# The layer norm in front of the FFN computed by ScalarE, three tiles ahead, instead of by VectorE

**Profile.** The page is one execution under the profiler, slowest core; times in us unless marked ns, Lnnn a source line. Parts: engine busy times, 40 slices in busy tenths (PEclk is TensorE's granted clock), DMA queues, the critical chain, the costliest instruction groups (busy, mean ns, idle before and its releaser), DMA issues. The chain is left out here.

```text
span 1191.3 us, 22408 instructions
## 1 busy us (share of the span) xinstructions
PE 1105.5 (93%) x7786; PEld 638.6 (54%) x7786; DVE 1030.8 (87%) x1771; ACT 414.6 (35%) x651; POOL 428.9 (36%) x500
## 2 busy tenths in 40 slices
PE   5899999999999988789998998999899999989997
PEld 4777777777777644344444444444444444444453
DVE  6888888888888769999999999999999999999973
ACT  5455555555555532121222212122221212222121
POOL 5466666666666522321222132122213212221211
PEclk8999999999999999999999999999999999999999
DMA  6111111111111001211221221122122112212210
GB/s 207 37 37 53 35 53 35 53 37 53 35 53 35 9 1 26 50 42 50 62 55 42 60 65 42 48 64 55 42 58 67 42 48 63 57 42 57 61 51 27
DMA packets 41713, 59.90 MB, mean 50 GB/s; under 512 B 10044, under 2 KB 28093, under 8 KB 41687
## 3 DMA queue, kind: packets, MB, share of 16 engines
q1 hardware_dynamic: 41253, 59.53, 17.6%
q10 hardware_dynamic: 434, 0.01, 0.0%
HBM read 21.62 MB, written 8.39 MB: 25 GB/s over the span
## 5 line engine op out<-in xcount | busy, mean ns | idle before, releaser
L1056 POOL TENSOR_TENSOR h_q<-h_neg,h_nscale 128x768 f32<-128x768 f32 x64 | 101.9, 1592 | 388.3 <-DVE h_neg L1213 388.3
L1372 PE MATMUL down_ps<-Fh,hTh 128*128 128x512 f16 x352 | 134.2, 381 | 49.5 <-DVE hTl L1247 46.2
L1338 PE MATMUL up_ps<-Fh,zTh 128*128 128x512 f16 (+1 forms) x384 | 139.4, 363 | 7.2 <-DVE h L1190 7.2
L1097 ACT ACTIVATE h_abs<-h_x 128x768 f32<-128x768 f32 x64 | 47.3, 783 | 274.5 <-DVE h_x L1201 274.5
L1338 PE MATMUL gate_ps<-Fh,zTh 128*128 128x512 f16 (+1 forms) x384 | 138.8, 361 | 2.6 <-PEq L139 1.1
L1338 PE MATMUL up_ps<-Fh,zTl 128*128 128x512 f16 (+1 forms) x384 | 139.4, 363 | 0.0
L1338 PE MATMUL up_ps<-Fl,zTh 128*128 128x512 f16 (+1 forms) x384 | 139.4, 363 | 0.0
L1338 PE MATMUL gate_ps<-Fh,zTl 128*128 128x512 f16 (+1 forms) x384 | 138.8, 361 | 0.0
L1338 PE MATMUL gate_ps<-Fl,zTh 128*128 128x512 f16 (+1 forms) x384 | 138.8, 361 | 0.0
L1372 PE MATMUL down_ps<-Fh,hTl 128*128 128x512 f16 x352 | 134.2, 381 | 0.0
L1372 PE MATMUL down_ps<-Fl,hTh 128*128 128x512 f16 x352 | 134.0, 381 | 0.0
(11 more groups left out here) (186 smaller groups left out, 2795.9 us busy)
## 6 DMA issues: line engine op xcount, KB each, us to landing
landed<-turned SPq DMA_DIRECT2D x464, 60.0 KB, 2.0
w_raw<-in_units SPq DMA_DIRECT2D x33, 256.0 KB, 2.8
X<-in_x SPq DMA_DIRECT2D x32, 256.0 KB, 2.7
out_x<-X SPq DMA_DIRECT2D x32, 256.0 KB, 2.1
X<-in_Wk SPq DMA_DIRECT2D x2, 512.0 KB, 6.9
X<-in_Wq SPq DMA_DIRECT2D x2, 512.0 KB, 9.1
X<-in_Wv SPq DMA_DIRECT2D x1, 1024.0 KB, 9.6
X<-in_Wo SPq DMA_DIRECT2D x1, 1024.0 KB, 10.7
```

What stands on the lines that cost most here:

```text
L1056: nc.gpsimd.tensor_tensor(blocks(h_q[:, halves[i]]), blocks(h_neg[:, halves[i]]), block_scalars(h_nscale[:, half_blocks[i]], half_blocks[i ...
L1097: nc.scalar.activation(h_abs[:, halves[i]], h_x[:, halves[i]], ACT.Abs, scale=STEP).then_inc(S["h_abs"], 1)
L1338: last = nc.tensor.matmul(dst[:, 0:width(c)].rearrange("p (u n) -> p u n", n=P), x[:, a, at], w[:, units + first:units + first + count, k, :],
L1372: last = nc.tensor.matmul(down_ps[:], x[:, a, at], K[y][:, w], start=(i == 0 and n == 0), stop=(i == NT - 1 and n == 2))
```

**Starting point.**

- median time: 1192.48 us (1192.36 to 1192.52, 3 runs)
- span of the profiled execution: 1191.3 us
- TensorE (PE) busy: 1105.5 us, 93%
- VectorE (DVE) busy: 1030.8 us, 87%
- ScalarE (ACT) busy: 414.6 us, 35%
- GpSimd (POOL) busy: 428.9 us, 36%
- TensorE waiting ahead of the first down product of a tile: 49.5 us, 46.2 of them for hTl of VectorE
- VectorE waiting for rstd of GpSimd, 440 to 1180 us: 28.7 us, 30 times
- granted TensorE clock, 440 to 1180 us: 1.00

**Reference program.**

```python
def _layernorm(x, axis=-1, eps=1e-05):
    m = jnp.mean(x, axis=axis, keepdims=True)
    v = jnp.var(x, axis=axis, keepdims=True)
    return (x - m) / jnp.sqrt(v + eps)
...
def fp4_quant_dequant(x):          # blocks of 16
    scale = jnp.maximum(jnp.max(jnp.abs(xb), axis=-1, keepdims=True) / 6.0, 1e-12)
    xn = xb / scale
    idx = jnp.searchsorted(_MID, jnp.abs(xn))
    q = _GRID[idx] * jnp.sign(xn) * scale
...
gate = fp4_linear(x, w_gate)       # 512 -> 1408
y = fp4_linear(x, w_up)            # 512 -> 1408
h = jax.nn.silu(gate) * y
return fp4_linear(h, w_down)       # 1408 -> 512
...
x = x + jnp.tanh(g_xattn[0]) * xattn(_layernorm(x), ctx, mask, Wq, Wk, Wv, Wo)
x = x + jnp.tanh(g_ffn[0]) * ffn(_layernorm(x), w_gate, w_up, w_down)
```

**Patch.** The statistics of VectorE (bn_stats, bn_aggr) and its normalisation leave. ScalarE copies the tile to `row` with a running sum, GpSimd turns that into minus the mean, ScalarE squares the centred row with a running sum, GpSimd makes variance, rstd and shift in four operations, and ScalarE applies scale and shift to give z. This is done for tile t + 3 in step t, where VectorE did it for tile t + 2. The quantisation of z stays two tiles ahead. In the queues of ScalarE and GpSimd two pairs of steps at the end are written out, where one was, as the three last steps differ.

```diff
--- before.py
+++ after.py
@@ -63,14 +63,16 @@
 EPS = 1e-5
 
 
-def over_tiles(eng, emit, emit_last=None):
+def over_tiles(eng, emit, emit_last=None, tail=1):
 
     def pair(j):
         emit(2 * j, 0, j)
         emit(2 * j + 1, 1, j)
 
     pair(0)
-    with eng.Fori(1, PAIRS - 1) as j:
+    with eng.Fori(1, PAIRS - tail) as j:
+        pair(j)
+    for j in range(PAIRS - tail, PAIRS - 1):
         pair(j)
     emit(TILES - 2, 0, PAIRS - 1)
     if emit_last:
@@ -942,7 +944,10 @@
         ident, X = K["ident"], K["X"]
         Fh4, Fl4 = (K[n][:].rearrange("p (u c n) -> p u c n", c=KC, n=P) for n in ("Fh", "Fl"))
 
-        stats, moments, var_eps, rstd = sb("f_stats", [P, 2, 6]), sb("f_moments", [P, 2, 2]), sb("f_var_eps", [P, 2]), sb("f_rstd", [P, 2])
+        x_sum, neg_mean, square_sum, var, var_eps, rstd, shift = (sb("f_" + n, [P, 2]) for n in (
+            "x_sum", "neg_mean", "square_sum", "var", "var_eps", "rstd", "shift"))
+        share, minus_share = sb("share", [P, 1]), sb("minus_share", [P, 1])
+        row, squares = sb("row", [P, D]), sb("squares", [P, D], BF16)
         z, z_x, z_abs, z_neg, z_q = (sb(n, [P, D]) for n in ("z", "z_x", "z_abs", "z_neg", "z_q"))
         z_amax, z_scale, z_inv, z_nscale = (sb(n, [P, WBLK]) for n in ("z_amax", "z_scale", "z_inv", "z_nscale"))
         zTh, zTl = K["zTh"], K["zTl"]
...
@@ -1032,11 +1037,19 @@
 
         @block.gpsimd
         def _(pool):
+            def ln_mean(t, a):
+                pool.wait_ge(S["x_sum"], t)
+                nc.gpsimd.tensor_tensor(neg_mean[:, a:a + 1], x_sum[:, a:a + 1], minus_share[:], ALU.mult).then_inc(S["neg_mean"], 1)
+
             def ln_rstd(t, a):
-                pool.wait_ge(S["moments"], t)
-                nc.gpsimd.tensor_tensor(var_eps[:, a:a + 1], moments[:, a, 1:2], K["eps"][:], ALU.add).then_inc(S["eps_added"], 1)
+                pool.wait_ge(S["square_sum"], t)
+                nc.gpsimd.tensor_tensor(var[:, a:a + 1], square_sum[:, a:a + 1], share[:], ALU.mult).then_inc(S["var"], 1)
+                pool.wait_ge(S["var"], t)
+                nc.gpsimd.tensor_tensor(var_eps[:, a:a + 1], var[:, a:a + 1], K["eps"][:], ALU.add).then_inc(S["eps_added"], 1)
                 pool.wait_ge(S["eps_added"], t)
                 nc.gpsimd.tensor_tensor(rstd[:, a:a + 1], var_eps[:, a:a + 1], K["neg_half"][:], ALU.pow).then_inc(S["rstd"], 1)
+                pool.wait_ge(S["rstd"], t)
+                nc.gpsimd.tensor_tensor(shift[:, a:a + 1], neg_mean[:, a:a + 1], rstd[:, a:a + 1], ALU.mult).then_inc(S["shift"], 1)
 
             def z_quantise(t):
                 pool.wait_ge(S["z_neg"], t)
@@ -1057,20 +1070,42 @@
                                         block_scalars(h_nscale[:, half_blocks[i]], half_blocks[i].stop - half_blocks[i].start),
                                         ALU.mult).then_inc(S["h_q"], 1)
 
+            nc.gpsimd.memset(share[:], 1.0 / D).then_inc(S["share"], 1)
+            nc.gpsimd.memset(minus_share[:], -1.0 / D).then_inc(S["share"], 1)
+            pool.wait_ge(S["share"], 2)
+            ln_mean(1, 1)
             ln_rstd(1, 1)
+            ln_mean(2, 0)
+            ln_rstd(2, 0)
             z_quantise(1)
 
             def step(t, a, j):
+                if ahead(t, 3):
+                    ln_mean(t + 3, 1 - a)
+                    ln_rstd(t + 3, 1 - a)
                 if ahead(t, 2):
-                    ln_rstd(t + 2, a)
                     z_quantise(t + 2)
                 h_quantise(t, 0)
                 h_quantise(t, 1)
 
-            over_tiles(pool, step)
+            over_tiles(pool, step, tail=2)
 
         @block.scalar
         def _(act):
+            def ln_sum(t, a):
+                wait_past(act, S["z"], t - 1)
+                nc.scalar.activation(row[:], tile(t), ACT.Copy, accum_out=x_sum[:, a:a + 1]).then_inc(S["x_sum"], 1)
+
+            def ln_square(t, a):
+                act.wait_ge(S["neg_mean"], t)
+                nc.scalar.activation(squares[:], row[:], ACT.Square, bias=neg_mean[:, a:a + 1],
+                                     accum_out=square_sum[:, a:a + 1]).then_inc(S["square_sum"], 1)
+
+            def ln_apply(t, a):
+                act.wait_ge(S["shift"], t)
+                wait_past(act, S["z_x"], t - 1)
+                nc.scalar.activation(z[:], row[:], ACT.Identity, bias=shift[:, a:a + 1], scale=rstd[:, a:a + 1]).then_inc(S["z"], 1)
+
             def z_magnitude(t):
                 act.wait_ge(S["z_x"], t)
                 wait_past(act, S["z_neg"], t - 1)
@@ -1106,12 +1141,22 @@
                 act.wait_ge(S["down"], t - 1)
                 nc.scalar.activation(hTh[:, t % 2, cols(c)], late_ps[c][:, 0:width(c)], ACT.Copy).then_inc(S["late_hi"], 1)
 
+            ln_sum(1, 1)
+            ln_square(1, 1)
+            ln_apply(1, 1)
             z_magnitude(1)
+            ln_sum(2, 0)
+            ln_square(2, 0)
+            ln_apply(2, 0)
 
             def step(t, a, j):
                 gate(t, a, 0)
+                if ahead(t, 3):
+                    ln_sum(t + 3, 1 - a)
                 if ahead(t, 2):
                     z_magnitude(t + 2)
+                if ahead(t, 3):
+                    ln_square(t + 3, 1 - a)
                 if ahead(t, 1) and not is_tile(t, 0):
                     z_high(t + 1, 1 - a)
                 if past(t, 2):
@@ -1122,27 +1167,18 @@
                 if is_tile(t, TILES - 1):
                     for c in range(NC):
                         late_high(LATE, c)
+                if ahead(t, 3):
+                    ln_apply(t + 3, 1 - a)
                 gate(t, a, 2)
                 h_magnitude(t, 0)
                 h_magnitude(t, 1)
 
-            over_tiles(act, step)
+            over_tiles(act, step, tail=2)
             for c in range(NC):
                 late_high(TILES - 1, c)
 
         @block.vector
         def _(dve):
-            def ln_stats(t, a):
-                nc.vector.bn_stats(stats[:, a, :], tile(t)).then_inc(S["stats"], 1)
-
-            def ln_moments(a):
-                nc.vector.bn_aggr(moments[:, a, :], stats[:, a, :]).then_inc(S["moments"], 1)
-
-            def ln_apply(t, a):
-                dve.wait_ge(S["rstd"], t)
-                nc.vector.tensor_scalar(z[:], tile(t), moments[:, a, 0:1], rstd[:, a:a + 1],
-                                        ALU.subtract, ALU.mult).then_inc(S["z"], 1)
-
             def z_block_max(t):
                 dve.wait_ge(S["z"], t)
                 nc.vector.tensor_reduce(z_amax[:], blocks(z[:]), AX.X, ALU.max, apply_absolute_value=True).then_inc(S["z_amax"], 1)
@@ -1263,10 +1299,6 @@
                 nc.vector.scalar_tensor_tensor(out=tile(t), in0=down_ps[:], scalar=out_factor[:], in1=tile(t),
                                                op0=ALU.mult, op1=ALU.add).then_inc(S["out"], 1)
 
-            ln_stats(1, 1)
-            dve.wait_ge(S["stats"], 1)
-            ln_moments(1)
-            ln_apply(1, 1)
             z_block_max(1)
             z_block_scale(1)
             z_block_inverse(1)
@@ -1275,14 +1307,9 @@
 
             def step(t, a, j):
                 more = ahead(t, 2)
-                if more:
-                    ln_stats(t + 2, a)
-                    dve.wait_ge(S["stats"], t + 2)
                 if past(t, 2):
                     scale_out(t - 2, a)
                 if more:
-                    ln_moments(a)
-                    ln_apply(t + 2, a)
                     z_block_max(t + 2)
                     z_block_scale(t + 2)
                     z_block_inverse(t + 2)
```

More of the change, by code:

```diff
@@ L967, in ffn @@
         S = {n: sem("f_" + n) for n in (
-            "stats", "moments", "eps_added", "rstd", "z", "z_amax", "z_scale", "z_inv", "z_x", "z_abs", "z_sum", "z_neg", "z_q",
+            "x_sum", "neg_mean", "square_sum", "share", "var", "eps_added", "rstd", "shift", "z", "z_amax", "z_scale", "z_inv", "z_x", "z_abs", "z_sum", "z_neg", "z_q",
             "zT_ps", "zT_hi", "zT_lo", "gate", "up", "silu", "h", "h_amax", "h_scale", "h_inv", "h_x", "h_abs", "h_sum", "h_neg", "h_q",
```

**Estimate beforehand.** It took VectorE to set the FFN's pace before and TensorE to bound it after: 1192.5 - 46 + 1 = 1147.5, put at 1148 us for VectorE's thin slack; range 1141 to 1162 us.

**After the run.** The kernel now needs 4.4% less time.

The changed kernel takes 1140.2 us (median of 4, 1139.9 to 1140.48), the kernel before, beside it, 1192.5 us: the ratio is 0.9558, 95% interval 0.9545 to 0.9572. That is 52 us less.

What follows compares the result with a forecast made beforehand.

Steps and rivals of the forecast that it cites:

- The main cause: In the FFN, VectorE sets the pace and TensorE loses 46.2 us waiting for hTl; relieving VectorE recovers nearly all.
- the way to the other side: ScalarE's in-order queue: squares wait for GpSimd's mean, hTh and silu come late; 3 us a tile, about 1235 us; slower 0.04.
- the gain is cut off at TensorE: FFN tiles: VectorE would need 20.9 us, TensorE 21.4 us, so the gain is 1.7 us a tile over 27 to 28.
- The start: Start of the FFN: a longer layer-norm chain for tiles 1 and 2 adds about 1 us.
- a slack that was thought thin: VectorE's slack in the FFN is only 0.5 us a tile; a small stretch by GpSimd's extra operations would show.
- the three passes: New ScalarE passes over 512 columns in each FFN tile, at 631 ns each, about 1.9 us a tile.

Runs made afterwards that it cites:

- the lead alone: The kernel before, with statistics, aggregation and rstd made one tile earlier, three tiles ahead, still on VectorE and GpSimd; 1160.2 us, ratio 0.9721.

**Why the prediction was right in kind and too small in size.**

The forecast was that the kernel gets faster because VectorE's queue, which set the pace of the FFN, loses more than TensorE had been waiting, so that TensorE becomes the bound, with 1148 us as the likeliest time and 1141 us as the low end. Measured were 1140.2 us, 8 us less than the likeliest time and just under the range. What made the kernel faster is the tile time of the FFN: it fell from 23.21 us, set by VectorE, to 21.38 us, set by TensorE, and that is 50.7 of the 53.2 us between the two profiled runs.

**The main cause held.** Before, TensorE waited 46.2 us for VectorE's hTl, about 1.66 us in each tile; after, it has none from the first residual to the last tiles and is busy in 200 of 200 us. Two experiments show that the loop now goes by TensorE and by nothing else: with a statistics instruction of 0.68 us put back into VectorE's queue the kernel took 0.9564 of the time before, and with the layer norm left out altogether its loop kept the same 21.38 us a tile (the changed kernel took 0.9558 of the time before, and 21.38 us a tile).

**What VectorE gave up.** The forecast took 2.25 us a tile out of VectorE's queue, a wait of 0.93 us for GpSimd's rstd and some 1.3 us of work; between the residual's end and the block maximum 2.19 us went (2.44 to 0.25 us). The two parts are now known apart. With the statistics and rstd made a tile earlier, but all on VectorE and GpSimd as before, the 0.93 us wait is gone and the time is 1160.2 us; that is 33 of the 52 us. The other 19 us come from moving the 1.4 us of work, of which TensorE's pace let 0.82 us a tile count. Moving it without the lead took 1242.0 us in one run, 49 us more than before: this is the way to the other side that the forecast priced at 1235 us, except that it came as VectorE waiting 4.36 us a tile for z, and not by late hTh and silu. In the changed kernel the three tiles of lead hide that chain entirely.

**The step that failed: "the gain is cut off at TensorE: 1.7 us a tile, some 27 to 28 tiles, nearly the whole of the 46.2 us".** The cut-off was right and mis-sized: the 27 intervals between residuals gave 50.7 us, not 46. Two of the reasons are two ways to the same 49.3 us, and the third comes on top.

- The tile time was read from one interval, 23.12 us; the loop has two steps in its body, which take 23.12 and 23.30 us, 23.21 us on the mean. Against 21.385 us after, that is 1.825 us a tile, 49.3 us in 27. With 23.12 us and the forecast's 21.39 us it is 46.7 us.
- The sum of the idle rows, 46.2 us, was taken as the ceiling, and it is none. A tile before has 1.66 us of idle time, 44.8 us in 27, and yet takes 1.825 us longer than one without a wait; with the lead alone it has 0.65 us (0.61 and 0.70 by turns) and takes 0.82 us longer. Both times 0.17 us are missing, 4.5 us in 27 tiles. An up product of 384 columns is shown busy for 0.33 us, while the next begins after 0.16 us (the rows below). So the last one before a stall is shown busy for 0.17 us in which the next would already have begun, and the idle row leaves that out, once a stall.
- The other 1.4 us is a first interval of 19.99 us, in which VectorE, a little behind when the loop begins, catches up at its own pace.

The forecast's 21.4 us a tile for TensorE is what was measured, but by luck. It multiplied a busy share of a window by the tile time. The window from 900 to 1100 us holds nine stalls in 8.6 tiles, which makes the share too low, and the 0.17 us booked as busy makes it too high. Taken over 500 to 1120 us (575.21 of 620 us busy) the same working gives 21.5 us.

TensorE's timeline in the kernel before, at the end of such a wait (start, busy us, instruction):

```profile
905.13 0.33 PE L1338 MATMUL up_ps<-Fh,zTl 128*128 128x384 f16 x1
907.12 0.39 PE L1372 MATMUL down_ps<-Fh,hTh 128*128 128x512 f16 x1 [1.67 <-DVE hTl L1247]
907.35 0.38 PE L1372 MATMUL down_ps<-Fl,hTh 128*128 128x512 f16 x1
907.57 0.38 PE L1372 MATMUL down_ps<-Fh,hTl 128*128 128x512 f16 x1
```

From the start of the last up product to that of the first down product it is 1.99 us, where unstalled products of 384 columns follow one another after 0.16 us: 1.83 us were lost, and the row says 1.67 us.

**The start was forecast 1 us longer and became 2.7 us shorter.** The longer chain is there: the first block maximum of the FFN begins 4.2 us after its first product, where it was 2.4 us before. But VectorE sets the pace in the first steps too, and the forecast had not counted them. Already the block maximum of tile 3 comes 27.0 us after the first product, where it was 27.7 us. With the lead alone, whose first block maximum comes no later than before, this stretch, from the first product to the first residual, got 3.2 us shorter; with the layer norm left out it got 5.8 us shorter.

**Half a microsecond was added for a slack that was thought thin.** The forecast gave VectorE 20.9 us a tile. That is what it needs with hTl, a product of 1408 columns, at 2.48 us, as in every tile before: with the layer norm left out hTl took 2.48 us in every tile of the loop, and where VectorE had something to catch up, it went at 20.85 to 20.95 us. In the changed kernel it went at 19.99 us there, and at 20.6 to 20.8 us with the 0.68 us instruction put back. The difference is hTl: 1.63 us in those tiles, and in every second tile after them. It is stretched where GpSimd's z_q, the last multiplication of the quantisation of z, starts first:

```profile
909.25 1.63 DVE L1283 TENSOR_TENSOR hTl<-landed,hTh 128x1408 f16<-128x1408 f32 x1
...
930.63 2.48 DVE L1283 TENSOR_TENSOR hTl<-landed,hTh 128x1408 f16<-128x1408 f32 x1
```

```profile
909.36 2.43 POOL L1060 TENSOR_TENSOR z_q<-z_neg,z_nscale 128x512 f32<-128x512 f32 x1
...
930.19 1.44 POOL L1060 TENSOR_TENSOR z_q<-z_neg,z_nscale 128x512 f32<-128x512 f32 x1
```

These are the changed kernel's VectorE and GpSimd in two tiles. In the first hTl starts 0.11 us ahead of z_q, and z_q takes 2.43 us; in the second z_q starts 0.44 us ahead, and hTl takes 2.48 us. Where the two do not meet, with the instruction put back, they take 1.62 and 1.05 us. It is the five short GpSimd operations ahead of z_q that move it back: in the first tile its input is ready at 908.7 us, but the last of the five ends at 909.4 us, past the start of hTl; in the second it ends at 930.2 us. With the layer norm left out, and the five with it, z_q starts 0.44 us ahead of hTl in every tile of the loop.

The Trainium skill, SBUF — State Buffer, section "SBUF: two separate sides", says that VectorE and GpSimd share a port pair which the one that starts first keeps for its whole instruction, when VectorE's has two SBUF inputs and GpSimd's reads SBUF; the trace agrees, with 0.85 us more for hTl and 1.4 us more for z_q where it came second. The 1.44 us of z_q in the other tile has VectorE's zTl, with two inputs too, still under way at its start (930.03 to 930.71 us).

With TensorE as the bound, none of this reaches the time: the loop takes 21.38 us a tile with hTl at 1.62 us in every tile (the instruction put back) as with 2.48 us in every tile (the layer norm left out). It also means that the instruction put back did not take 0.68 us of VectorE's slack: its busy time grew by 0.28 us a tile.

**The rest.** The first stage, untouched, ended 1.2 us earlier in the profiled run, and the part after the loop became 1.3 us longer. Together, rounded: -46 became -50.7, +1 became -2.7, the added 0.5 fell away, and -1.2 and +1.3 came on top; that leads from 44.5 us to the 53.2 us between the two profiled spans.

**Right, and shown by the rows after:** once the loop runs, the new ScalarE work is not waited for. hTh and silu came in time: VectorE's hTl waited for hTh only behind the last of the 27 intervals, 0.2 us, and in the last tile, 3.7 us, where the kernel before had 1.6 and 5.4 us; TensorE waited for silu once, 1.1 us, 13 us into the FFN. The sizes of the new work were off: the three passes, forecast at 1.9 us a tile, take 0.62, 0.71 and 0.81 us, and each of the first two is followed by a read of its sum, 0.19 us, 2.5 us in all; and GpSimd has five small operations, not the six of the forecast. On engines with time to spare neither reached the kernel's time. Nor did the new functions cost table loads: both traces have two, of 1.28 us each. The Trainium skill, ScalarE: Activation LUTs, section "Table sets: the hidden batching unit", says that copy, identity and abs lie in every table set, and by that page none was due for them.

**What to carry to other kernels.**

When an engine's queue sets the pace and another waits for it, the gain of taking work out of the queue is the smaller of what is taken out and what the other one lacks; read the second from the difference of tile times, over a whole body of the loop, since the idle rows leave out a part of each stall (0.17 us of 1.83 us here). Try the lead before the move: making the statistics a tile earlier gave 33 of 52 us and moved nothing, while the move without the lead lost 49 us. When one engine has become the bound, an instruction put back on the other shows whether that one has slack; how much it used up must be read from the busy time, as other instructions can get shorter (0.68 us put back, 0.28 us longer busy a tile here).

**What the runs showed of the hardware.**

The granted clock of TensorE fell now and then in the kernel that had the engines moved without the lead, of which there is one run. Its waits for hTl are 2.9 to 3.0 us in 16 tiles and 0.9 to 1.8 us in the others, and in 500 to 1120 us the granted clock is 0.97, where the kernel before, with 1.66 us waits, has 1.00. TensorE's timeline there:

```profile
842.87 0.39 PE L1390 MATMUL down_ps<-Fh,hTh 128*128 128x512 f16 x1 [2.92 <-DVE hTl L1274]
843.10 0.38 PE L1390 MATMUL down_ps<-Fl,hTh 128*128 128x512 f16 x1
843.32 0.38 PE L1390 MATMUL down_ps<-Fh,hTl 128*128 128x512 f16 x1
843.53 0.58 PE L1390 MATMUL down_ps<-Fh,hTh 128*128 128x512 f16 x1
843.91 0.63 PE L1390 MATMUL down_ps<-Fl,hTh 128*128 128x512 f16 x1
844.34 0.63 PE L1390 MATMUL down_ps<-Fh,hTl 128*128 128x512 f16 x1
844.76 0.63 PE L1390 MATMUL down_ps<-Fh,hTh 128*128 128x512 f16 x1
```

After a wait of 2.92 us the matmuls start 0.22 us apart, and from 843.9 us on 0.43 us apart: the lower level, 1.2 instead of 2.4 GHz. The windows view has both this stretch and the tile ahead of it, which began with a wait of 3.01 us and kept its clock (1.00 against 0.62 in the column PEclk):

```profile
818.30:842.80 24.50, 21.66 (x105) 10.09 (x105) 20.30 (x34) 7.58 (x13) 5.90 (x8) 1.00 0.19 51
843.90:848.00 4.10, 4.10 (x13) 1.56 (x12) 4.03 (x9) 0.00 (x0) 0.00 (x0) 0.62 0.06 15
```

Of the 16 waits of 2.9 to 3.0 us 11 were followed within 2 us by matmuls at the lower level, and none of the shorter ones was; what decides between the 11 and the 5 stays open. It costs little there, because TensorE has waits to lose: the tile that follows a slow stretch waits less (1.52 us near 868 us), and the interval between residuals stays 24.67 us but for two of 25.3 us. What it would cost in a kernel that TensorE bounds was not tried.
